# A sparse graph layer on eight cores: the first row gathers lose their wait for a fixed selection

**Profile.** How to read it: one execution, slowest core, us unless ns; L and a number is a source line. 1 busy time by engine, 2 the same in 40 slices (tenths; PEclk the granted TensorE clock), 3 DMA queues, 4 the chain that set the end, 5 groups by cost and what they waited for, 6 DMA issues and landing times.

```text
span 299.0 us, 3381 instructions; the slowest of 8 cores (282.1 to 299.0 us)
## 1 busy us (share of the span) xinstructions
PE 146.5 (49%) x871; PEld 98.1 (33%) x871; DVE 152.9 (51%) x283; ACT 140.7 (47%) x262; POOL 83.1 (28%) x104
## 2 busy tenths in 40 slices
PE   0154153626557566526853946394475515156650
PEld 0010010202114121314752846283464505046440
DVE  0121242558284969387975575535347442465342
ACT  1761464638464684153544443435347444444331
POOL 8000000000000017666254335543345431400012
PEclk9999987657767557755778679966977556555755
DMA  7999999999999917999999999999999999997102
GB/s 227 296 288 328 321 331 358 336 339 347 335 358 328 320 76 215 299 338 341 337 336 344 343 340 337 343 337 317 321 338 344 342 341 328 349 337 279 55 0 71
DMA packets 16344, 89.08 MB, mean 298 GB/s; under 512 B 2884, under 2 KB 5188, under 8 KB 6264
## 3 DMA queue, kind: packets, MB, share of 16 engines
q0 software_dynamic: 8784, 54.07, 53.3%
q1 hardware_dynamic: 7536, 34.74, 34.8%
HBM read 98.63 MB, written 0.52 MB: 332 GB/s over the span
## 4 chain that ended last, share of the span: by engine, by line
DMA 61%; issue 11%; SPq 10%; PE 6%; DVE 5%; POOL 3%; ACT 1%; POOLq 1%; DVEq 0%; ACTq 0%
DMA ring<-rest,row_at 43%; DMA ring<-own_t 18%; SPq L311 8%; PE ps_out L865 3%; POOL ring L394 2%; PE ps_out L818 2%; DVE parts L621 2%; SPq L320 2%; ACT junk L445 1%; DVE t_store L526 1%; POOL dinv L401 1%; POOLq L77 0%; ACT ring L455 0%; PE ps_rank L844 0%; DVE own_support L555 0%
## 5 line engine op out<-in xcount | busy, mean ns | idle before, releaser
L394 POOL DMA_INDIRECT ring<-rest,row_at x60 | 62.0, 1034 | 179.4 <-issue 114.8
L455 ACT ACTIVATE ring<-ring 128x1088 f32<-128x1088 f32 x60 | 66.6, 1110 | 87.9 <-DMA ring<-rest,row_at 87.9
L621 DVE TENSOR_REDUCE parts<-ring 128x1 f32<-128x960 f32 x60 | 68.4, 1149 | 45.1 <-DMA ring<-rest,row_at 38.4
L445 ACT ACTIVATE junk<-ring 128x1024 bf16<-128x1024 f32 x56 | 58.7, 1048 | 44.0 <-DMA ring<-own_t 44.0
L865 PE MATMUL ps_out<-support,t_store 128*128 128x128 f32 x240 | 52.2, 407 | 24.0 <-DVE support L638 24.0
L865 PEld LDWEIGHTS ps_out<-support,t_store 128*128 128x128 f32 x240 | 49.9, 316 | 26.8 <-issue 26.8
L818 PE MATMUL ps_out<-ring,hot 128*32 128x512 f32 x224 | 46.8, 979 | 0.1
L798 PE MATMUL ps_rank<-marks,before 128*128 128x4 bf16 x14 | 2.3, 164 | 49.9 <-DVE marks L491 49.7
L491 DVE TENSOR_SCALAR marks<-col_abs 128x4 bf16<-128x4 f32 x14 | 2.4, 169 | 47.3 <-ACT junk L445 47.3
L879 PE MATMUL ps_sup<-w_t_sb,x_t 128*128 128x128 f32 x30 | 9.6, 414 | 29.1 <-ACT x_t L462 29.1
L798 PEld LDWEIGHTS ps_rank<-marks,before 128*128 128x128 bf16 x14 | 1.4, 100 | 66.4 <-issue 66.4
(11 more groups left out here) (97 smaller groups left out, 123.4 us busy)
## 6 DMA issues: line engine op xcount, KB each, us to landing
ring<-own_t SPq DMA_DIRECT2D x28, 1024.0 KB, 28.1
own_block<-own_cols SPq DMA_DIRECT2D x4, 1024.0 KB, 30.4
ring<-rest,row_at POOLq DMA_INDIRECT x60, 24.9
base<-x_own SPq DMA_DIRECT2D x1, 512.0 KB, 24.7
out<-base SPq DMA_DIRECT2D x4, 128.0 KB, 1.9
w_t_sb<-w_t SPq DMA_DIRECT2D x1, 64.0 KB, 16.6
bias<-b SPq DMA_DIRECT2D x1, 64.0 KB, 17.4
t_store<-own_t,row_at POOLq DMA_INDIRECT x1
```

Source lines behind the costliest of these rows:

```text
L394: nc.gpsimd.indirect_dma_start(out=a_load(g, h), out_offset=None, in_=rest[h], in_offset=bass.IndirectOffsetOnAxis(ap=row_at[:, g:g + 1], ...
L445: nc.scalar.activation(junk[:, k % 2], c_tile(k), ACT.Abs, accum_out=col_abs[:, k:k + 1])\
L455: nc.scalar.activation(share, share, ACT.Copy, accum_out=parts[:, g, H + h:H + h + 1])\
L621: nc.vector.tensor_reduce(parts[:, g, h:h + 1], a_part(g, h)[:, 0:V_COLS], AX_X, ALU.add)\
```

**Timings so far.**

| what | value |
|---|---|
| time, median of 3 runs | 299.4 us (299.3 to 300.79) |
| profiled execution, its own time | 300.85 us |
| span of its slowest core (core 1) | 299.0 us |
| spans of all cores | 282.1 to 299.0 us |
| TensorE, VectorE, ScalarE, GpSimd busy | 49%, 51%, 47%, 28% |
| moved by DMA | 89.08 MB, mean 298 GB/s |

**Task.**

```python
a_hat = adj + eye(N)
dinv = sum(a_hat, axis=1) ** -0.5
support = x @ W.T + b
y = (dinv[:, None] * a_hat * dinv[None, :]) @ support
out = layernorm(x + y)        # over the 128 features, eps 1e-5
```

**Patch.** The wait of gather group 0 for selection number 12 is removed, and the constant with it. Each gather still waits for its row numbers (`at_ready`) and for its own slot (`selected`, or the sums of the slot's last gather). By the slot alone, the first gather needs selection 9, the next two selection 10, and so on by two, up to selection 14.

```diff
-FIRST_GATHER = 11
...
             def gather(g):
-                if g == 0:
-                    pool.wait_ge(selected, FIRST_GATHER + 1)
                 if g == OVER_AT:
                     pool.wait_ge(over_at_ready, 1)
...
                 else:
                     pool.wait_ge(at_ready, (g if g < OVER_AT else g - 1) + 1)
                 for h in range(H):
                     old = load_no(g, h) - RING
                     if old < BATCHES:
                         pool.wait_ge(selected, old // WB + 1)
```

**Forecast.** Memory transfers were taken to bound the kernel before and after the change. Some 10 us gained at the hand-over less 4 us lost gave 6 us net, reaching the end: 293.5 us, range 288.5 to 298.5 us.

**After the run.** The kernel now needs 1.4% more time.

The kernel became slower: 303.62 us median (301.86 to 305.57, 4 runs) against 299.35 us (297.36 to 300.79, 4 runs), ratio 1.0139 with a 95% interval of 1.009 to 1.0187. The profiled execution took 304.86 us; the slowest core, core 1 again, has a span of 303.1 us.

What follows compares the result with a forecast made beforehand.

Steps and rivals of the forecast that it cites:

- The DMA engines bound the kernel at the hand-over, and the fixed wait held the old gap open: Hand-over from stream to gathers, 102 to 114 us: the removed wait holds open a gap of 8.3 us idle.
- The later selections come perhaps 8 us later: Stream's last batches: early gathers share the queues, delaying later selections, own-row degrees and first row sums by perhaps 8 us.
- The queues may run thin for 2 to 5 us: After nine or so gathers land: the ring is nearly full, new gathers wait for sums, queues run thin 2 to 5 us.
- the 4 us of the sum: Loss subtracted in the net, 10 - 4 = 6 us, with queues expected to run thin for 2 to 5 us.
- forecast: 10: Gain at the hand-over: 8.3 us idle plus about 2 us of low rate, some 10 us.
- VectorE works off the backlog: Row sums: VectorE takes 1.15 us a tile and waited 38 us for gathers, so it should catch up.
- The way to the other side: Early gathers delay the stream's end, sums start late, the idle stretch moves and grows: about 302 us; slower, chance 0.08.

**Why the prediction was wrong.**

The main cause: without the fixed wait, gathers go while seven batches of the stream are still under way, the two kinds of transfer share the core's 16 DMA engines, and the stream's last selection ends at 137.2 us in place of 121.1 us. Everything that keeps the engines fed behind it comes as late: the first gather into a slot freed by row sums (below, the first refill) goes at 146.6 us in place of 130.7 us. By then all 11 gathers that the ring can hold had been sent, and the DMA engines stood idle for 9.6 us between 120 and 150 us, where the old gap at 102 to 114 us had held 8.3 us. With the same gathers issued at the same places but nearly without bytes, the last selection ended at 122.1 us.

- **The DMA engines bound the kernel at the hand-over, and the fixed wait held the old gap open: right.** With the first gather made to wait for selection 11 (the kernel before: 12; the changed kernel: the slot alone, selection 9), the DMA share stayed at 0.93 or more from 84 to 264 us, and the kernel took 294.5 us.
- **The later selections come perhaps 8 us later: the step that failed.** The last came 16.1 us later. The prediction put one figure on the delay; it built up from step to step, with 3.3 us at selection 12, 10.9 us at selection 13 and 16.1 us at selection 14. Each late selection frees two slots, two gathers go into them, and these share the engines with the next two batches, so each step of the loop took 11 to 13 us. Before, batches came 3.2 us apart (read from 97.7, 100.9, 104.1 and 107.3 us); with the gathers beside them they came 5.3 to 6.5 us apart (105.3, 111.7, 118.2, 123.9 and 129.2 us). A stream batch sent at 87.0 us, ahead of all gathers, landed only 42.0 us later (before: 30.2 us for the longest on the chain). The Trainium skill, page "DMA: Bandwidth & Descriptors", section "Queues, rings and completion order", says that each DMA engine takes turns between its queues packet by packet. The trace agrees: the gap between batches nearly doubled, and a batch sent ahead of all gathers took longer to land.
- **The queues may run thin for 2 to 5 us: too small by the same step.** The gap gave back nearly what was forecast, but its price was three times the 4 us of the sum. With the time missing against a rate of 340 GB/s on core 1, (340 - rate) x 6 / 340 for each stretch of 6 us, 102 to 126 us gained 9.4 us (forecast: 10) and 126 to 168 us lost 12.4 us (forecast: 4). The stretch behind the last selection is not shorter for coming later: from its end to the first refill it took 9.7 us before and 9.4 us after. It has to be covered by gathers still under way. Before, all 11 were sent from 111 to 125 us and covered it; after, nine had been sent by 128 us, and two were left.
- **VectorE works off the backlog: not where it mattered.** It has idle time in the later groups, but what lies between the last selection and the first refill is one chain: the packing's result, the own degrees, and GpSimd's root of these, behind which GpSimd sends the refill. Moving that root back and four of VectorE's sums ahead, into idle time of VectorE, fed the engines in that place (share 0.56 to 1.04 from 144 to 150 us). But in that run the last selection came another 2.1 us later, for a reason that stays open, the share fell earlier (0.28 from 126 to 132 us, 0.22 from 138 to 144 us), and the fifth refill went at 158.2 us in place of 155.0 us: 305.7 us in all.
- **The way to the other side was named, with 302 us, and it is what happened.** The prediction gave slower a chance of 0.08. What it lacked was a count: up to the first refill the engines can do no more than the stream's rest and 11 gathers, however early these start. The gathers' queue was busy for 53.3% of 299 us in 60 gathers, about 2.65 us each. Without gathers beside it the stream had 3.7 us of work left at 102 us, by the shares of 0.52 and 0.10 in the gap. An estimate from these numbers: 102 + 3.7 + 11 x 2.65 = 135 us is the latest first refill that leaves no gap. On the slowest core it was 130.7 us before, 133.6 us with selection 11, 140.4 us with three gathers early, and 146.6 us after. Most of a delay beyond that is lost: on the mean of the eight cores the first refill went at 133.3, 139.1 and 146.2 us in these last three kernels, and their spans were 286.5, 290.9 and 298.1 us.

Not settled: some 1.4 us of the 4.3 us, on the slowest core. There the missing transfer time of the hand-over grew by 2.9 us (10.3 to 13.2 us), the time by 4.3 us. On the mean of the eight cores, from 102 to 264 us, the two fit: 7.0 us more are missing (8.9 to 15.9 us), and the spans are 6.5 us longer (291.6 to 298.1 us). The change cost most cores more than the metric shows: the slowest core, which had the largest gap before, lost 4.1 us of span, the mean of the eight 6.5 us.

**What to carry to other kernels.**

When two streams hand over a ring, count what the ring lets the queues do until the consumer frees its first slot, and compare that with when this slot comes; starting the second stream earlier adds nothing to the count, and if it delays the end of the first stream it moves the consumer away. Of the starts tried here, the best came when the first stream's transfers were nearly done: one selection earlier than before took 294.5 us, three gathers too early 296.7 us, all by their slots alone 303.6 us, the original wait 299.4 us. A wait that looks like lost time may be what keeps one stream's transfers ahead of another's.

**What the runs showed of the hardware.**

Behind an idle stretch the DMA engines, though busy, moved less for some 12 us: in the kernel before 277 and 287 GB/s at DMA shares of 0.96 and 0.97 (114 to 126 us), in the kernel after 275 and 306 GB/s at 0.98 and 0.99 (150 to 162 us), against some 340 GB/s later at the same share. Idle time is not needed for it: in the kernel after, 108 to 114 us moved 298 GB/s at 0.97 with full shares ahead of it. A share near 1 is thus no proof of the full rate; no run here tells why.
